# The next chunk's maxima among the up products, down products between features and attention products, layer norm outputs on ScalarE

## The chip, the cores and the metric

The kernel runs on one core of a Trainium2 chip. The metric is the device time of one execution in microseconds. The engines are TensorE (PE, its weight loads PEld), VectorE (DVE), ScalarE (ACT), GpSimd (POOL) and SyncE (SP); each works through its own list of instructions in order and waits on semaphores for the others.

## The reference

One layer of a graph network over 8192 nodes of 512 features: three branches on the normalised input are added to the input, and a second block follows.

```python
xn = layernorm(x)
gnn = segment_sum(w_edge * (xn @ Wg.T)[src], dst)          # 131072 edges, sorted by dst
h = layernorm(xn) * g1 + be1                               # mix branch
q, k, v = split(h @ Wqkv + bqkv)                           # 8 heads of 64
q', k' = exp(q @ Pmat - max), exp(k @ Pmat - max)          # 256 random features a head
att = (q' @ (k'.T @ v)) / (q' @ sum(k'))
x1 = xn + att @ Wproj + bproj
mix = x1 + gelu(layernorm(x1) * g2 + be2 @ W1 + b1) @ W2 + b2
x = x + gnn + mix
out = x + gelu(layernorm(x) @ tril(W1f) + b1f) @ tril(W2f) + b2f
```

The maximum in q' is over the 256 features of one head and one node.

## The kernel before

The kernel has three stages over 16 chunks of 512 nodes (four blocks of 128, index t). The first (to about 1569 us) makes q, k, v and the product kv, and stores q and the graph messages h to memory. The second, the one that the change touches, makes the mix branch chunk by chunk and, in between, the sums over edges. The third (from about 3720 us) is the last block. Matrices are split into a high and a low 16-bit half, and each product is three 16-bit products.

A chunk of the second stage, in TensorE's order before the change:

- **maxima** ("e", L1690): for each t four products (a pair of heads each, 128x512) whose values VectorE reduces to maxima (`nmax`, L1250). VectorE scales them to 16 bits (`nm16`, L1255), TensorE turns them (L1702), ScalarE copies them to `maxT` (L764).
- **down products** of the chunk before ("down" t, L1611, 24 matmuls): for t = 0, 1, 2 they stand between the maxima of t and t + 1. VectorE adds the result to `x1` (`take_down`, L1217), SyncE stores it as y (L472). The product of t = 3 stands behind the projection (to `y3`, stored at L476).
- **features** ("f", L1661, with the maximum subtracted by L1666): eight units of two banks. ScalarE's exponential (L754) frees a bank.
- **attention products** (L1675), divided by VectorE (L1271, L1272), turned ("a", L1683), split by ScalarE (L758) and VectorE (L1278).
- **projection** (L1738, L1744), added to `xnb` (L1196), then layer norm on VectorE (`norm_rows`): statistics, a root by steps of tiny instructions, and four outputs `z2` (L1208). TensorE waits for all four, turns them (L1471), ScalarE (`both`, L746 and L747) and VectorE (L1311) split them into `h2T`.
- **up products** ("up" j = 0 to 7, L1420, 12 matmuls each): ScalarE takes each with two gelus (L746, L747), VectorE makes the low half (L1311) and for odd j adds the input (`add_x`, L1235).

All products named in quotes share four PSUM banks in turn, in the order that `b_orders` writes out: `take` waits until the bank's last use, four places before, has been read.

The sums over edges run in places between these steps (`fill(place)`; `SEG_AT` names the places, `SEG_FULL` the number of sums at each, 40 a chunk; chunk 0 has none, the last one 16 by `SEG_LESS`). One sum is two gathers of 128 rows by GpSimd into a ring of four sums (L643), six matmuls (L1602), an accumulation into one of eight buffers by VectorE (L1175) and the one-hot matrices for the sum two places later (L1164). SyncE frees the buffers in order: for each it loads two numbers (L498, L499) and stores it where they say so (`flush`, L488). Between flushes, at places counted in sums, SyncE also stores y (`store_y`), loads the next q when all features are done (`load_q`, L464), loads the next xn when the projection is taken (`load_xn`, L468) and stores y3.

## Time and profile before

| | us |
|---|---|
| median of 3 runs (4057.29 to 4058.16) | 4057.89 |
| the profiled execution, its own time | 4054.4 |
| its span (first to last instruction) | 4052.3 |
| PE busy | 3530.4 (87%) |
| DVE busy | 2452.8 (61%) |
| POOL busy | 2231.6 (55%) |
| ACT busy | 1240.9 (31%) |
| mean granted TensorE clock | 0.938 |

Times in the rows below are counted from the start of the span. An engine's idle time is given with the operation that ended it (its releaser). The granted clock is a share of full speed, 1.00 being 2.4 GHz and 0.50 being 1.2 GHz.

### The profile page before, as it was taken

The numbers are of one execution on the slowest core, as the hardware profiler recorded it, in microseconds if no ns is written. First come the engines' busy times: TensorE is split into PE (matmuls) and PEld (weight loads), VectorE is DVE, ScalarE is ACT, GpSimd is POOL, SyncE is SP. The second block draws the span as 40 slices with busy tenths as digits, with TensorE's granted clock in tenths as the row PEclk, the third lists the DMA queues.
The fourth block names the chain that finished last, engine by engine and source line by source line (L and its number), as shares of the span: only waits on it lengthen the run. The fifth ranks groups of instructions, "written<-read, shape, count | busy, mean of one in ns | idle before, by whom it ended". The sixth has DMA issues, their size and how long they took to land.

```text
span 4052.3 us, 79927 instructions
## 1 busy us (share of the span) xinstructions
PE 3530.4 (87%) x20598; PEld 1761.5 (43%) x20598; DVE 2452.8 (61%) x5425; ACT 1240.9 (31%) x2222; POOL 2231.6 (55%) x2217
## 2 busy tenths in 40 slices
PE   6299999999999998788888888888988888898899
PEld 2144455544555545344334434443443344344455
DVE  5755555455554544566666666666666666765676
ACT  0233343333333332222212122221212221222676
POOL 1217777777777777556556565565656565552000
PEclk9699999999999997899999999999999999999999
DMA  2211112111111111456556656665666565664353
GB/s 81 78 60 51 52 44 65 45 54 55 44 55 55 54 34 44 156 181 197 185 173 210 184 182 187 199 187 173 207 186 184 181 214 178 186 188 151 128 206 138
DMA packets 244412, 529.89 MB, mean 131 GB/s; under 512 B 78420, under 2 KB 78548, under 8 KB 239512
## 3 DMA queue, kind: packets, MB, share of 16 engines
q0 software_dynamic: 124928, 303.70, 26.0%
q1 hardware_dynamic: 110616, 205.18, 14.3%
q10 hardware_dynamic: 8448, 16.78, 1.2%
q14 instruction: 323, 2.65, 0.2%
q8 instruction: 97, 1.59, 0.2%
HBM read 420.83 MB, written 104.66 MB: 130 GB/s over the span
## 4 chain that ended last, share of the span: by engine, by line
PE 67%; DVE 15%; issue 11%; ACT 3%; DVEq 2%; DMA 2%; SPq 0%; POOL 0%; ACTq 0%; POOLq 0%
PE ps L1420 22%; PE ps L1602 9%; PE ps L1611 7%; PE ps L1514 6%; PE ps L1675 5%; PE ps L1738 3%; PE ps L1661 3%; PE ps L1800 3%; DVE nmax L1250 2%; PE ps L1490 1%; DVE slots L1049 1%; DVE nmax L1106 1%; PE ps L1503 1%; PE ps L1666 1%; DVE arena L1164 1%
## 5 line engine op out<-in xcount | busy, mean ns | idle before, releaser
L643 POOL DMA_INDIRECT arena<-h_d,slots x1152 | 1184.2, 1028 | 860.2 <-PE ps L1602 578.6
L635 POOL DMA_INDIRECT slots_d<-edge x1024 | 1006.5, 983 | 481.5 <-issue 334.3
L1175 DVE SCALAR_TENSOR_TENSOR arena<-arena,keep,ps 128x512 f32<-128x512 f32 x576 | 428.7, 744 | 322.0 <-PE ps L1602 249.5
L1602 PE MATMUL ps<-arena 128*64 128x512 f16 x3456 | 492.7, 404 | 44.0 <-DVE arena L1164 40.1
L1611 PE MATMUL ps<-w_s,arena 128*128 128x512 f16 x1536 | 384.9, 407 | 112.8 <-DVE nmax L1250 108.4
L1420 PE MATMUL ps<-arena 128*128 128x512 f16 x1536 | 364.5, 392 | 30.8 <-ACT arena L724 29.3
L1420 PE MATMUL ps<-arena,w_s 128*128 128x512 f16 x1536 | 356.3, 384 | 26.6 <-DVE arena L1311 26.6
L1164 DVE SCALAR_TENSOR_TENSOR arena<-lane_ids,slots 128x128 f16<-128x128 f32 x1156 | 351.7, 346 | 0.2 <-DVE slots L1323 0.2
L1611 PEld LDWEIGHTS ps<-w_s,arena 128*128 128x128 f16 x1536 | 149.8, 103 | 336.8 <-DVE nmax L1250 124.3
L1602 PEld LDWEIGHTS ps<-arena 128*64 128x64 f16 x3456 | 161.0, 113 | 287.4 <-issue 113.3
L1514 PE MATMUL ps<-arena 128*128 128x65 f32 x2048 | 263.1, 291 | 11.7 <-DVE kv L1069 11.7
L1514 PEld LDWEIGHTS ps<-arena 128*128 128x128 f32 x2048 | 254.1, 206 | 25.0 <-issue 18.0
L1311 DVE TENSOR_TENSOR arena<-arena 128x512 f16<-128x512 f32 x192 | 132.6, 691 | 194.2 <-ACT arena L747 194.1
L1420 PEld LDWEIGHTS ps<-arena 128*128 128x128 f16 x1536 | 147.9, 101 | 226.9 <-ACT arena L724 39.1
L1675 PEld LDWEIGHTS ps<-kv,arena 128*128 128x128 f32 x2048 | 235.4, 193 | 19.4 <-ACT arena L754 18.5
L1420 PEld LDWEIGHTS ps<-arena,w_s 128*128 128x128 f16 x1536 | 142.2, 99 | 232.6 <-issue 46.9
L1675 PE MATMUL ps<-kv,arena 128*128 128x65 f32 x2048 | 242.6, 277 | 0.0
L1049 DVE TENSOR_REDUCE slots<-ps 128x4 f32<-128x512 f32 x256 | 175.2, 684 | 104.0 <-PE ps L1503 99.1
L724 ACT ACTIVATE arena<-ps,nmax 128x256 f32<-128x256 f32 x512 | 196.6, 479 | 119.6 <-DVE nmax L1106 119.5
L1106 DVE TENSOR_REDUCE nmax<-ps 128x2 f32<-128x512 f32 x256 | 161.4, 682 | 108.9 <-PE ps L1490 108.9
L754 ACT ACTIVATE arena<-ps 128x512 f32<-128x512 f32 x256 | 138.6, 595 | 244.8 <-PE ps L1666 244.8
L1420 PE MATMUL ps<-arena,slots 128*128 128x512 f16 x768 | 183.6, 390 | 28.7 <-ACT arena L724 28.7
(228 smaller groups left out, 4508.6 us busy)
## 6 DMA issues: line engine op xcount, KB each, us to landing
arena<-h_d,slots POOLq DMA_INDIRECT x1152
arena<-qT_d SPq DMA_DIRECT2D x17, 1024.0 KB
arena<-xn_d SPq DMA_DIRECT2D x17, 1024.0 KB, 6.2
agg_d<-arena SPq DMA_DIRECT2D x129, 128.0 KB
arena<-in_x SPq DMA_DIRECT2D x16, 1024.0 KB
xn_d<-arena SPq DMA_DIRECT2D x16, 1024.0 KB, 4.5
qT_d<-arena SPq DMA_DIRECT2D x16, 1024.0 KB
h_d<-arena SPq DMA_DIRECT2D x16, 1024.0 KB, 4.4
```

What stands on the lines that cost most here:

```text
L635: pool.indirect_dma_start(out=slots_d, out_offset=bass.IndirectOffsetOnAxis(ap=addr[:, c:c + 1], axis=0), in_=rec[:, c, :], in_offset=None ...
L643: pool.indirect_dma_start(out=ring[:, gr % GS, t, :], out_offset=None, in_=h_d, in_offset=bass.IndirectOffsetOnAxis(ap=slots[:, gr * GT + ...
L724: ins = a.activation(kp[:, h % 2, t, e * NF:(e + 1) * NF], mm_bank(MM_A["e", m])[:, e * NF:(e + 1) * NF], ACT.Exp, bias=nmax[:, m, e:e + 1])
L1049: vec.tensor_reduce(pos[:, r * SORT_COLS:(r + 1) * SORT_COLS], ps[:, RANK_BANK, :].rearrange("p (b c) -> p c b", c=SORT_COLS), X, ALU.max)\
L1106: vec.tensor_reduce(nmax[:, m, :], mm_bank(MM_A["e", m]).rearrange("p (e f) -> p e f", e=2), X, ALU.max, negate=True).then_inc(max_made, 1)
L1164: last = vec.scalar_tensor_tensor(oh[:, b * SUP + t, :, :], lane_ids[:, :].unsqueeze(1).broadcast_to([P, 2, LANES]), slots[:, bass.ds(c, 1 ...
L1175: vec.scalar_tensor_tensor(acc[:, k % AR, :], acc[:, (k - 1) % AR, :], keep[:, bass.ds(s, 1)], ps[:, SEG0 + k % 2, :], ALU.mult, ALU.add). ...
L1420: ins = mm(bank, lhs[p], rhs[q], start=start and c == 0, stop=c == n - 1)
L1514: ins = mm(ps[:, KV_BANK, r * VW:(r + 1) * VW], kp[:, h % 2, t // 2 * 2 + e, f:f + P], v[:, t, 2 * h + e, :], start=t == 0, stop=t == NT - 1)
L1602: ins = mm(ps[u * LANES:(u + 1) * LANES, SEG0 + k % 2, :], oh[:, k % 2 * SUP + u, p, :], ring[:, gr % GS, k % GSUP * SUP + u, q * D:(q + 1 ...
L1611: ins = mm(bank, gT[:, p, j, t * P:(t + 1) * P], w2_s[:, q, j, :], start=j == 0 and c == 0, stop=j == JB - 1 and c == len(PARTS) - 1)
L1675: ins = mm(att_out[:, t // 2, t % 2 * 2 + e, :], qpT[h % 2][:, 2 * f + e, t * P:(t + 1) * P], kv[:, 2 * h + e, f, :], start=f == 0, stop=f ...
```

## The change

- The maxima of chunk i + 1 are made during chunk i: after each of the up products 0 to 3 come four maximum products, and their turns come after up 1 to up 4. VectorE's reductions stand behind its subtraction for the same up product. Chunk 0's maxima are made ahead of the loop. The last chunk makes none (an order of its own, `MM_BL`).
- The down products 0, 1 and 2 of the chunk before stand behind feature 1, behind attention product 0 and behind attention product 1. With them move VectorE's `take_down` and, to behind the third, the addition of the projection's bias to `xnb`.
- The four layer norm outputs are made by ScalarE as x times rstd plus shift; VectorE makes shift = -mean times rstd.
- ScalarE's wait for the last low half of the chunk before stands ahead of exponential 4, not 0.
- The sums over edges are spread anew: none behind up 0 to 3, two behind up 4 to 7, up to three at a place. SyncE's code is the same, but its places are counted in sums: it stores y after 16 flushed buffers of a chunk (before: 8), loads q after 16 and loads xn after 24 (both as before).

```diff
-def b_orders(first):
-    mm = []
-    for t in range(NT):
-        mm += [("e", PAIRS * t + h) for h in range(PAIRS)]
-        if not first and t < NT - 1:
-            mm.append(("down", t))
+def b_orders(first=False, last=False):
     feature = lambda *units: [("f", 2 * u + e) for u in units for e in range(2)]
-    mm += feature(0, 1, 2, 3, 4) + [("a", 0)] + feature(5, 6) + [("a", 1)] + feature(7) + [("a", 2), ("a", 3)] + some("proj")
-    if not first:
-        mm.append(("down", NT - 1))
-    return order_of(mm + some("up", JB))
-MM_B1 = b_orders(True)
-MM_B = b_orders(False)
+    down = lambda t: [] if first else [("down", t)]
+    mm = feature(0, 1) + down(0) + feature(2, 3) + down(1) + feature(4) + [("a", 0)] + feature(5) + down(2)
+    mm += feature(6) + [("a", 1)] + feature(7) + [("a", 2), ("a", 3)] + some("proj") + down(3)
+    for j in range(JB):
+        mm.append(("up", j))
+        if j < NT and not last:
+            mm += [("e", PAIRS * j + h) for h in range(PAIRS)]
+    return order_of(mm)
+MM_B1 = b_orders(first=True)
+MM_B = b_orders()
+MM_BL = b_orders(last=True)
 HL_BT = order_of(some("att") + some("h") + some("up", JB))
 HL_B = len(HL_BT)
-MM_B0 = CHUNKS * len(MM_A)
+MM_B0 = CHUNKS * len(MM_A) + MS
...
-SEG_AT = ("d0 m0 d1 m1 d2 m2 m3 x f1 f3 n0 f4 f5 n1 f6 f7 n2 n3 p y h0 h1 h2 h3 u0 u1 u2 u3 u4 u5 u6 u7").split()
-SEG_FULL = (2, 1, 2, 1, 2, 1, 2, 1, 1, 1, 1, 1, 1, 1, 1, 1, 2, 2, 2, 2) + (1,) * (KB + JB)
-SEG_LESS = (0, 1, 0, 1, 0, 1, 1, 0, 1, 1, 1, 1, 1, 1, 1, 1, 2, 2, 0, 0) + (0,) * (KB + JB)
+SEG_AT = ("d0 m0 f3 n0 d1 m1 f4 f5 n1 d2 m2 f6 f7 n2 n3 p y h0 h1 h2 h3 u0 u1 u2 u3 u4 u5 u6 u7").split()
+SEG_FULL = (2, 3, 1, 2, 2, 2, 1, 1, 2, 1, 3, 1, 1, 2, 2, 2, 2, 0, 1, 0, 1, 0, 0, 0, 0, 2, 2, 2, 2)
+SEG_LESS = (1,) * 15 + (0, 1) + (0,) * (KB + JB)
...
+            def max_row(i, t):
+                act.wait_ge(mt_full, i * NT + (t + 1))
+                a.activation(maxT[:, t * P:(t + 1) * P], ps[:, TR0 + t % 2, t * P:(t + 1) * P], ACT.Copy)\
+                    .then_inc(mt_made, 1)
+            def b_chunk(i, last=False):
                 first = isinstance(i, int) and i == 0
-                for t in range(NT):
-                    act.wait_ge(mt_full, i * NT + (t + 1))
-                    a.activation(maxT[:, t * P:(t + 1) * P], ps[:, TR0 + t % 2, t * P:(t + 1) * P], ACT.Copy)\
-                        .then_inc(mt_made, 1)
-                if not first:
-                    hold(act, lo_made, b_val(i - 1, ("up", JB - 1)))
                 for u in range(FU):
+                    if u == 4 and not first:
+                        hold(act, lo_made, b_val(i - 1, ("up", JB - 1)))
                     feature_exp(i, u)
                     if u in (9, 13):
                         att_high(i, (u - 9) // 4)
...
+                hold(act, rows_made, i + 1)
+                for t in range(NT):
+                    a.activation(z2[:, t, :], x1[:, t, :], ACT.Identity, bias=shift[:, t:t + 1], scale=rstd[:, t:t + 1])\
+                        .then_inc(z2_made, 1)
...
+                    if 1 <= j <= NT and not last:
+                        max_row(i + 1, j - 1)
+            for t in range(NT):
+                max_row(0, t)
...
-                for t in range(NT):
-                    vec.tensor_scalar(z2[:, t, :], x1[:, t, :], mv[:, t, 0:1], rstd[:, t:t + 1], ALU.subtract, ALU.mult)\
-                        .then_inc(z2_made, 1)
+                vec.scalar_tensor_tensor(shift[:, :], mv[:, :, 0], -1.0, rstd[:, :], ALU.mult, ALU.mult)\
+                    .then_inc(rows_made, 1)
...
+            def maxima_b(i, t, value, bank):
+                for h in range(PAIRS):
+                    m = PAIRS * t + h
+                    dve.wait_ge(mm_full, value(("e", m)))
+                    vec.tensor_reduce(nmax[:, m, :], bank(("e", m)).rearrange("p (e f) -> p e f", e=2),
+                                      X, ALU.max, negate=True).then_inc(max_made, 1)
+                if t >= 2:
+                    hold(dve, mt_full, i * NT + (t - 1))
+                hold(dve, max_made, i * MS + (CHUNKS * MS + PAIRS * (t + 1)))
+                vec.tensor_scalar(nm16[:, t % 2, :, 0:HEADS],
+                                  nmax[:, PAIRS * t:PAIRS * (t + 1), :].rearrange("p h e -> p (h e)").unsqueeze(1)
+                                  .broadcast_to([P, 4, HEADS]), 1.0 / MAX_SCALE, None, ALU.mult).then_inc(nm_made, 1)
...
-                for t in range(NT):
-                    for h in range(PAIRS):
-                        m = PAIRS * t + h
-                        dve.wait_ge(mm_full, mm_b(i, ("e", m)))
-                        vec.tensor_reduce(nmax[:, m, :], bank_b(i, ("e", m)).rearrange("p (e f) -> p e f", e=2),
-                                          X, ALU.max, negate=True).then_inc(max_made, 1)
-                    if t >= 2:
-                        hold(dve, mt_full, i * NT + (t - 1))
-                    hold(dve, max_made, i * MS + (CHUNKS * MS + PAIRS * (t + 1)))
-                    vec.tensor_scalar(nm16[:, t % 2, :, 0:HEADS],
-                                      nmax[:, PAIRS * t:PAIRS * (t + 1), :].rearrange("p h e -> p (h e)").unsqueeze(1)
-                                      .broadcast_to([P, 4, HEADS]), 1.0 / MAX_SCALE, None, ALU.mult).then_inc(nm_made, 1)
-                    if t < NT - 1:
-                        fill(f"d{t}")
-                        if not first:
-                            take_down(i - 1, t)
-                    fill(f"m{t}")
-                fill("x")
-                hold(dve, xnb_loaded, i * 16 + 16)
-                vec.tensor_tensor(xnb, xnb, brow[:, 0, :].unsqueeze(1).broadcast_to([P, NT, D]), ALU.add)\
-                    .then_inc(xb_made, 1)
...
+                def down_step(t):
+                    fill(f"d{t}")
+                    if not first:
+                        take_down(i - 1, t)
+                    fill(f"m{t}")
+                down_step(0)
                 fill("f3")
                 divide(0)
                 fill("n0")
+                down_step(1)
                 fill("f4")
                 att_low(0)
                 fill("f5")
                 divide(1)
                 fill("n1")
+                down_step(2)
+                hold(dve, xnb_loaded, i * 16 + 16)
+                vec.tensor_tensor(xnb, xnb, brow[:, 0, :].unsqueeze(1).broadcast_to([P, NT, D]), ALU.add)\
+                    .then_inc(xb_made, 1)
                 fill("f6")
...
+                        if part == "up" and k < NT and not ends:
+                            maxima_b(i + 1, k, lambda key: mm_b(i, key), lambda key: bank_b(i, key))
...
+                maxima_b(0, t, lambda key: CHUNKS * len(MM_A) + (key[1] + 1), lambda key: mm_bank(key[1]))
...
+            def max_product(m, bank):
+                t, h = divmod(m, PAIRS)
+                mm(bank, qTb[:, 0, h, t * P:(t + 1) * P], pbd[:, 0, :], start=True, stop=True).then_inc(mm_full, 1)
+            def max_turn(i, t):
+                pe.wait_ge(nm_made, i * NT + (t + 1))
+                if t >= 2:
+                    pe.wait_ge(mt_made, i * NT + (t - 1))
+                mm(ps[:, TR0 + t % 2, t * P:(t + 1) * P], nm16[:, t % 2, :, :].rearrange("p g r -> p (g r)"), ident16,
+                   start=True, stop=True).then_inc(mt_full, 1)
...
-                pe.wait_ge(qb_loaded, i * 16 + 16)
-                for t in range(NT):
-                    for h in range(PAIRS):
-                        bank, = take(("e", PAIRS * t + h))
-                        mm(bank, qTb[:, 0, h, t * P:(t + 1) * P], pbd[:, 0, :], start=True, stop=True).then_inc(mm_full, 1)
-                    if t < NT - 1:
-                        if not first:
-                            if t == 0:
-                                pe.wait_ge(lo_made, b_val(i - 1, ("up", JB - 1)))
-                            down(i - 1, t, take(("down", t))[0], lambda: fill(f"d{t}"))
-                        else:
-                            fill(f"d{t}")
+                def down_step(t):
+                    if first:
+                        fill(f"d{t}")
+                    else:
+                        if t == 0:
+                            pe.wait_ge(lo_made, b_val(i - 1, ("up", JB - 1)))
+                        down(i - 1, t, take(("down", t))[0], lambda: fill(f"d{t}"))
                     fill(f"m{t}")
-                    pe.wait_ge(nm_made, i * NT + (t + 1))
-                    if t >= 2:
-                        pe.wait_ge(mt_made, i * NT + (t - 1))
-                    mm(ps[:, TR0 + t % 2, t * P:(t + 1) * P], nm16[:, t % 2, :, :].rearrange("p g r -> p (g r)"), ident16,
-                       start=True, stop=True).then_inc(mt_full, 1)
-                fill("x")
                 feature(0)
                 feature(1)
-                fill("f1")
+                down_step(0)
                 feature(2)
                 feature(3)
                 fill("f3")
                 att_product(0)
                 fill("n0")
+                down_step(1)
                 feature(4)
...
+                    if j < NT and not last:
+                        if j == 0:
+                            pe.wait_ge(qb_loaded, i * 16 + 32)
+                        for h in range(PAIRS):
+                            m = PAIRS * j + h
+                            max_product(m, take(("e", m))[0])
+                    if 1 <= j <= NT and not last:
+                        max_turn(i + 1, j - 1)
                     fill(f"u{j}")
+            pe.wait_ge(qb_loaded, 16)
+            for t in range(NT):
+                for h in range(PAIRS):
+                    m = PAIRS * t + h
+                    if m >= MMB:
+                        pe.wait_ge(max_made, CHUNKS * MS + (m + 1 - MMB))
+                    max_product(m, mm_bank(m))
+                max_turn(0, t)
```

## Rows read from the trace of the kernel before

**Rows 1.** The page: busy time by engine; the gathers' group of section 5.

```profile
PE 3530.4 (87%) x20598; PEld 1761.5 (43%) x20598; DVE 2452.8 (61%) x5425; ACT 1240.9 (31%) x2222; POOL 2231.6 (55%) x2217
...
L643 POOL DMA_INDIRECT arena<-h_d,slots x1152 | 1184.2, 1028 | 860.2 <-PE ps L1602 578.6
```

**Rows 2.** Timeline of PE: start us, us, engine, line, out<-in xcount [idle before <-releaser].

```profile
1808.93 1.05 PE L1690 MATMUL ps<-pbd,arena 128*128 128x512 f16 x4
...
2092.03 1.05 PE L1690 MATMUL ps<-pbd,arena 128*128 128x512 f16 x4
...
2231.87 1.05 PE L1690 MATMUL ps<-pbd,arena 128*128 128x512 f16 x4
...
3634.86 1.05 PE L1690 MATMUL ps<-pbd,arena 128*128 128x512 f16 x4
```

**Rows 3.** Timeline of PE, the head of a chunk, 2097 to 2136 us.

```profile
2097.70 5.30 PE L1611 MATMUL ps<-w_s,arena 128*128 128x512 f16 x12 [4.63 <-DVE nmax L1250]
...
2104.58 2.76 PE L1611 MATMUL ps<-w_s,arena 128*128 128x512 f16 x12
...
2110.58 2.76 PE L1611 MATMUL ps<-w_s,arena 128*128 128x512 f16 x12 [1.45 <-DVE nmax L1250]
...
2132.78 0.23 PE L1702 MATMUL ps<-arena 128*128 128x128 f16 x1 [1.89 <-DVE arena L1255]
...
2134.40 1.49 PE L1602 MATMUL ps<-arena 128*64 128x512 f16 x6 [1.39 <-DVE arena L1164]
```

**Rows 4.** Busy time by windows: PE, PEld, DVE, ACT, POOL, granted clock, DMA share, GB/s.

```profile
2098.00:2104.00 6.00, 6.00 (x20) 2.08 (x20) 1.62 (x4) 0.00 (x0) 0.00 (x0) 0.55 0.06 15
...
2134.00:2138.00 4.00, 3.60 (x18) 0.95 (x20) 3.18 (x9) 0.84 (x2) 3.08 (x4) 0.57 0.94 290
```

**Rows 5.** Timeline of DVE at the head of a chunk.

```profile
2096.96 2.48 DVE L1250 TENSOR_REDUCE nmax<-ps 128x2 f32<-128x512 f32 x4 [1.70 <-issue]
```

**Rows 6.** Timeline of DVE, POOL and PE around the layer norm's outputs.

```profile
2052.02 1.91 DVE L1208 TENSOR_SCALAR arena<-arena,mv,rstd 128x512 f32<-128x512 f32 x4 [0.15 <-DVE rstd L995]
...
2053.53 1.22 POOL L643 DMA_INDIRECT arena<-h_d,slots  x1 [2.16 <-issue]
...
2053.99 0.42 PEld L1471 LDWEIGHTS ps<-ident,arena 128*128 128x128 f32 x4 [4.21 <-DVE arena L1208]
```

**Rows 7.** Timeline of PE, ACT and DVE at one up product.

```profile
2064.26 2.76 PE L1420 MATMUL ps<-arena,w_s 128*128 128x512 f16 x12 [1.55 <-DVE arena L1311]
...
2067.06 0.69 ACT L746 ACTIVATE arena<-ps,b1c 128x512 f32<-128x512 f32 x1 [2.88 <-PE ps L1420]
...
2067.65 0.68 ACT L747 ACTIVATE arena<-ps,b1c 128x512 f16<-128x512 f32 x1
...
2068.47 0.69 DVE L1311 TENSOR_TENSOR arena<-arena 128x512 f16<-128x512 f32 x1 [0.58 <-ACT arena L747]
```

**Rows 8.** Timeline of ACT: the table load ahead of a chunk's exponentials.

```profile
2133.34 1.28 ACT L754 ACT_TABLE_LOAD   x1
```

**Rows 9.** Timeline of ACT in the first stage: four Identity passes of 128x512.

```profile
497.37 2.92 ACT L692 ACTIVATE arena<-arena,shift,nr 128x512 f32<-128x512 f32 x4
```

**Rows 10.** Timelines of POOL, SP and PE: two sums that waited for gathers.

```profile
1843.05 0.95 POOL L643 DMA_INDIRECT arena<-h_d,slots  x1 [0.30 <-issue]
...
1847.62 0.42 SPq L472 DMA_DIRECT2D y_d<-arena  x1
...
1848.05 0.94 POOL L643 DMA_INDIRECT arena<-h_d,slots  x1 [0.30 <-issue]
...
1848.07 0.84 PE L1602 MATMUL ps<-arena 128*64 128x512 f16 x6 [1.18 <-DMA arena<-h_d,slots]
...
1856.02 0.84 PE L1602 MATMUL ps<-arena 128*64 128x512 f16 x6 [0.43 <-DMA arena<-h_d,slots]
```

**Rows 11.** Chain that ended last, in order of time: SyncE between two saved accumulators.

```profile
2161.68 0.28 SPq L498
...
2164.09 0.27 SPq L498
```

41 lines of the change are left out of this document (25 added, 16 removed).

## Prediction

> **What bounds the kernel now.** I read the page's busy shares first: TensorE is busy 87% of the span, VectorE 61%, GpSimd 55% [rows 1]. The change touches only the middle stage, 16 chunks from about 1569 to 3720 us, so that is the stretch to price. The first maximum product of a chunk starts at 1808.93 and, thirteen chunks later, at 3634.86 [rows 2]: 1825.93 / 13 = 140.46 us a chunk. A quiet chunk runs from 2092.03 to 2231.87, 139.84 us. In its TensorE timeline I looked for idle time. At the chunk's start TensorE stops for 4.63 us before the first down product, then 1.45 before the second and nearly the same before the third (two holes, 2.8), 1.89 before the last turn of the maxima and 1.39 before the segment sum after it [rows 3], 10.7 us in all. The clock adds to it: from 2098 to 2104 the granted clock is 0.55 and from 2134 to 2138 it is 0.57 [rows 4], mostly the 1.2 GHz level, right behind those holes. 0.55 over 6.0 us is 5.4 us at the lower level, half of it lost, 2.7; 0.57 over 4 us with 3.60 busy loses 1.5. That the same 12 matmuls take 5.30 us at 2097.70 and 2.76 at 2104.58 [rows 3] says the same. So the maxima at the head of a chunk cost 10.7 + 4.2 = 14.9 us beyond their work. The waits are for VectorE: its four reductions take 2.48 us a quarter, the first ones after a loop turn of 1.70 us [rows 5]. The second hole is the layer norm: TensorE waits 3.73 us for its outputs [rows 6].
>
> **The maxima among the up products.** The 14.9 us go. A chain comes back for each of the first four up products. Counted from the start of one at 2064.26 [rows 7]: its ScalarE pair starts at 2.80, the second of the pair ends at 3.39 + 0.68 = 4.07; VectorE's subtraction starts at 4.21 and holds it until about 4.82. Only then can it reduce the first maximum product (0.68, four in 2.48), to 5.50, and the next up product needs that product's bank: there are four banks, and four maximum products stand between two ups. With 0.06 to pass the release on, start to start is 5.56 us, and four times that 22.24. TensorE's own work in it is four ups of 2.70, 16 maximum products of 0.225 and 0.3 for turns, 14.7, so 7.55 us are idle, in holes of about 0.65 and 1.1 us. The last four ups carry two segment sums each; there VectorE's work (0.61, two steps of 1.2, at times 0.6) fits under TensorE's 2.70 + 1.42.
>
> **The head of the chunk afterwards.** ScalarE ends its last gelu 4.07 us after up 7's start, then turns its loop, which the trace does not show for it: I take VectorE's 1.70 (bounds 0, if it fetches ahead, and 3). Then come the exponential's table load, 1.28, so far hidden under a wait [rows 8], and one exponential, 0.60. Down product 0 wants that bank; TensorE gets there after two segment sums and two features, 1.42 + 2.16 after up 7's end. That leaves 1.5 us of wait. At m0 and m2 three segment sums stand in a row, and the third needs the one-hot that VectorE makes after the first: a step starts 1.30 after its sum and takes 0.66 + 0.61, against the 1.42 of two sums, so 1.2 us, twice. Against that, 23 segment sums that stood alone (0.77) become 8 and the others lie in pairs at 0.71: 0.9 saved.
>
> **Layer norm outputs on ScalarE.** VectorE's four take 1.91 us from 2052.02 [rows 6]. In their place stand one small product (0.16, and 0.15 to hand over) and four Identity passes; the same form takes 2.92 for four in the first stage [rows 9]. The transposes start 1.3 later. In exchange VectorE is free for down 3's result and the segments, and two segment sums stand among the transposes, not four; ScalarE's pairs at 1.36 set the pace, and up 0 starts 7.1 after the first transpose where it is 10.27 now. The two sums (1.45) are paid elsewhere: 1.3 - 3.17 + 1.45 = -0.4. A longer hole ahead (5.0 us) may keep the slow clock longer, +0.4. I take 0. The sum so far: 139.84 - 14.9 + 7.55 + 1.5 + 2.4 - 0.9 = 135.5 us a chunk.
>
> **What the moved segment sums meet.** This term decides. No sum stands in the first four ups now, so from up 4 to place n2 TensorE asks for 32. Before the 32nd it has four ups (10.8), eight features (8.6), three downs (16.2), three attention products of 3.72, two turns (1.2), 31 sums (22.5) and 3.9 of the waits above: it would be there 74.4 us after up 4's start. Each sum eats two gathers of GpSimd, 0.95 each with 0.30 between them [rows 10]: 2.50 a sum, or 2.66 by the page's mean of 1028 ns [rows 1]. The ring holds four sums' rows, so 28 pairs are issued in that stretch, the first one 1.66 after the first sum, which starts at 2.77. The 32nd sum's rows land at 2.77 + 1.66 + 27 x 2.50 + 1.25 + landing. Landing: a sum that waited for its rows ran at 1848.07, its second gather issued at 1843.05, 5.0 us; another ran at 1856.02, its second issued at 1848.05 just behind a store of y at 1847.62, 8.0 us [rows 10]. So the rows are there at 78.2 at best (2.50 and 5.0) and at 85.5 at worst (2.66 and 8.0): 3.8 to 11.1 us late. Which landing applies is set by SyncE's moved steps: the store of y now waits for down 2 and for 16 saved accumulators and stands directly ahead of the load of the next q, so 768 and 1024 KB are issued together about when TensorE nears n2. I take the common pitch and the disturbed landing, 3.8 + 3.0 = 6.8. A chunk is then 142.3 us, 1.8 over 140.46, in 14 chunk lengths +25. The ends add 2: chunk 0's layer norm has nothing beside it (1.3), and the last chunk, with few sums, about breaks even.
>
> The profiled execution took 4054.4 (span 4052.3, 2.1 around it); the runs' median is 3.5 higher. 4054.4 + 27 + 3.5 = **4085 us**.
>
> **A rule of the Trainium skill.** One gather has a gap of 2.16 us instead of 0.30 ahead of it, ended at 2053.53, during VectorE's four layer norm outputs [rows 6]. The Trainium skill, GPSIMD Engine Reference, in the table that opens it, has GpSimd share its SBUF interfaces with VectorE and suffer from VectorE's 2-port modes; the row agrees. With those outputs gone the pair comes 1.9 us earlier. The ring has slack there, so this is worth 0 in the sum; were the chain of gathers unbroken over the whole chunk, it would be at most 15 x 1.9 = 28 us, and the time 4057.
>
> **Rivals.** (a) The gathers keep their best pace and the two transfers miss them: 3.8 late, 139.3 a chunk, 14 x -1.16 + 2 = -14, **4044**. For it: most gathers of the trace follow at 1.25. It decides below 4.8 us of lateness. (b) The gathers do not bind: 135.5, 14 x -4.96 + 2 = -67, **3990**; it needs a landing near 1 us, against [rows 10]. (c) The clock falls among the up products or in the gather waits. For it: holes of 1.89 and 1.39 close together were followed by 0.57 [rows 3, 4], and the ups will have 1.75 us of holes in each 5.56. Against it: a hole of 1.45 before a long product was not. Two such falls a chunk at 1.5 us: +42, **4127**. The Trainium skill, TensorE: Matmul & The Clock Gate, section HAM oscillation, warns of long idle gaps alone; by it the short holes keep 2.4 GHz and this rival is worth nothing. (d) SyncE: saving one accumulator repeats every 2.4 us [rows 11], more with a store, eight accumulators are all the slack, and 32 sums in 75 us leave 2.35 a sum. If it ends after the gathers, some 1.5 us a chunk more: **4106**.
>
> **Chances.** The forecast 0.38 (25 us to either side), (a) 0.24, (b) 0.08, (c) 0.20, (d) 0.10. A measurement can tell about 0.2%, 8 us, from no change. Faster are (b), most of (a) and the low edge of the forecast's spread, 0.33; same 0.14; slower 0.53. The range leaves out (b) and the far end of (c): 4008 to 4132.
>
> **What would show it.** Right: up starts 5.56 apart for four and about 4.1 for four; idle time of TensorE ahead of segment sums put down to the gathers' landing, 5 to 9 us a chunk; four outputs in 2.9 us on ScalarE; GpSimd without a hole from up 4 to n2; no slow clock at down 0. Wrong: gather waits under 4.8 us a chunk, ups over 6 us apart, or VectorE held by SyncE.

## The result, and the profile after

| | before | after |
|---|---|---|
| median in the same session, us | 4057.59 | 4180.76 (4169.35 to 4192.79) |
| ratio, with its 95% interval | 1 | 1.0307 (1.0275 to 1.034) |
| profiled execution, us | 4054.4 | 4169.35 |

The change costs 3.1%. The forecast was 4085 with a range up to 4132: the sign was right, the size is outside. In the page of the changed kernel TensorE is busy for as long as before, in a longer span:

```profile
PE 3520.1 (84%) x20598; PEld 1805.0 (43%) x20598; DVE 2429.6 (58%) x5377; ACT 1285.1 (31%) x2286; POOL 2191.7 (53%) x2217
...
L648 POOL DMA_INDIRECT arena<-h_d,slots x1152 | 1144.6, 994 | 1027.6 <-PE ps L1624 727.6
```

GpSimd's gathers got a little shorter (994 ns against 1028, [rows 1]), yet its idle time ahead of them rose from 860 to 1028 us, and what it waits for is TensorE, which frees the ring's buffers. The chunk length comes from the first maximum product of a chunk, as in [rows 2] (timeline of PE; since the change it stands behind up product 0 of the chunk before):

```profile
1637.42 0.81 PE L1641 MATMUL ps<-pbd,arena 128*128 128x512 f16 x3
...
3722.91 0.81 PE L1641 MATMUL ps<-pbd,arena 128*128 128x512 f16 x3
```

Fourteen chunks lie between: 148.96 us each against 140.46, 8.5 us more; 14 x 8.5 = 119 is nearly the whole difference (115 between the two profiled executions, 123 between the medians). The groups of TensorE by line between 1680 and 3640 us (busy us, mean ns, then idle time before them and its releasers) say what it consists of. After:

```profile
L1624 PE MATMUL ps<-arena 128*64 128x512 f16 x3156 | 444.8, 404 | 162.5 <-DMA arena<-h_d,slots 122.7 <-DVE arena L1179 30.3 <-DVE arena L1190 8.1
L1442 PE MATMUL ps<-arena,w_s 128*128 128x512 f16 x1248 | 293.6, 386 | 79.6 <-DVE nmax L1256 52.4 <-DVE arena L1329 27.2
L1633 PE MATMUL ps<-w_s,arena 128*128 128x512 f16 x1265 | 289.2, 380 | 3.0 <-DVE arena L1211 3.0
L1711 PE MATMUL ps<-kv,arena 128*128 128x65 f32 x1696 | 225.3, 297 | 0.0
...
L1697 PE MATMUL ps<-arena,pbd 64*128 64x512 f16 x636 | 87.9, 382 | 0.0
L1641 PE MATMUL ps<-pbd,arena 128*128 128x512 f16 x208 | 62.4, 382 | 37.0 <-ACT arena L752 37.0
L1493 PE MATMUL ps<-ident,arena 128*128 128x128 f32 x208 | 46.9, 396 | 65.6 <-ACT arena L782 65.3 <-ACT arena L752 0.2
...
L1719 PE MATMUL ps<-ident,arena 128*128 128x128 f32 x208 | 40.4, 325 | 0.0
```

Before, the same view and window:

```profile
L1602 PE MATMUL ps<-arena 128*64 128x512 f16 x3360 | 479.7, 405 | 44.0 <-DVE arena L1164 40.1 <-DMA arena<-h_d,slots 3.4 <-issue 0.2
L1611 PE MATMUL ps<-w_s,arena 128*128 128x512 f16 x1338 | 338.9, 409 | 106.0 <-DVE nmax L1250 102.8 <-DVE arena L1196 3.2
L1420 PE MATMUL ps<-arena,w_s 128*128 128x512 f16 x1344 | 309.5, 380 | 21.8 <-DVE arena L1311 21.8
L1675 PE MATMUL ps<-kv,arena 128*128 128x65 f32 x1792 | 210.6, 276 | 0.0
L1661 PE MATMUL ps<-arena,pbd 64*128 64x512 f16 x672 | 104.1, 420 | 0.0
...
L1471 PE MATMUL ps<-ident,arena 128*128 128x128 f32 x224 | 45.0, 334 | 52.2 <-DVE arena L1208 52.2
...
L1683 PE MATMUL ps<-ident,arena 128*128 128x128 f32 x224 | 36.7, 286 | 0.0
L1702 PE MATMUL ps<-arena 128*128 128x128 f16 x56 | 12.8, 229 | 24.4 <-DVE arena L1255 24.4
```

A chunk has 40 sums of 6 matmuls, so 3360 are 14.0 chunks and 3156 are 13.15. All idle time of these groups is 248.4 us before, 17.7 a chunk, and 347.7 after, 26.4 a chunk. The waits at the head of the chunk (L1250, L1255) are gone; in their place stand waits of the sums for their gathered rows (122.7 us, 9.3 a chunk, 0.2 before), of the up and maxima products (116.6, 8.9 a chunk, 1.6 before) and for the layer norm (5.0 a chunk, 3.7 before). The difference of 8.7 is the chunk's 8.5. So TensorE's work takes as long as before, clock included. The mean duration of one matmul shows where the slow clock went: the down products fell from 409 to 380 ns and the features from 420 to 382, what the slow clock at the chunk's head had cost, but the attention products rose from 276 to 297 ns, their transposes (L1683, now L1719) from 286 to 325 and the layer norm's transposes from 334 to 396. For the attention products, one look at a longer gather wait shows why (timeline of PE, then the window's row, with the granted clock third from its end):

```profile
2328.38 1.49 PE L1624 MATMUL ps<-arena 128*64 128x512 f16 x6 [6.20 <-DMA arena<-h_d,slots]
...
2330.71 6.93 PE L1711 MATMUL ps<-kv,arena 128*128 128x65 f32 x32
```

```profile
2326.00:2340.00 14.00, 11.62 (x54) 8.96 (x54) 3.35 (x7) 0.60 (x1) 3.26 (x5) 0.51 0.46 166
```

After 6.20 us without rows, the granted clock is 0.51, nearly all at the 1.2 GHz level, and an attention product, 3.79 us long at 2277.20, takes 6.93. Of the 49 that the timeline of this window shows whole, six took 6.9 us; before the change none of 53 did. The up products stand exactly where the forecast put them, 5.56 apart, and those behind the first keep the full clock (timeline, and the window's row with 1.00):

```profile
2224.61 2.76 PE L1442 MATMUL ps<-arena,w_s 128*128 128x512 f16 x12 [1.05 <-DVE nmax L1256]
...
2230.17 2.76 PE L1442 MATMUL ps<-arena,w_s 128*128 128x512 f16 x12 [0.99 <-DVE nmax L1256]
```

```profile
2224.00:2244.00 20.00, 14.27 (x64) 5.90 (x64) 13.58 (x25) 4.63 (x9) 0.00 (x0) 1.00 0.00 0
```

The layer norm of the chunk stands just ahead (timeline of PE; then of ACT):

```profile
2209.67 1.97 PE L1493 MATMUL ps<-ident,arena 128*128 128x128 f32 x8 [5.03 <-ACT arena L782]
...
2217.67 4.14 PE L1442 MATMUL ps<-arena,w_s 128*128 128x512 f16 x12 [2.51 <-DVE arena L1329]
```

```profile
2206.68 2.93 ACT L782 ACTIVATE arena<-arena,shift,rstd 128x512 f32<-128x512 f32 x4 [21.00 <-DVE shift L1222]
```

The four passes take 2.93 us, as the first stage's form had said [rows 9], and up 0 follows 8.00 us after the first transpose. It takes 4.14 us instead of 2.76, behind two holes (granted clock 0.67 from 2217.6 to 2222). The timeline of POOL has the cause of the gather waits:

```profile
2245.70 1.32 POOL L648 DMA_INDIRECT arena<-h_d,slots  x1 [26.68 <-PE ps L1624]
...
2251.50 0.94 POOL L648 DMA_INDIRECT arena<-h_d,slots  x1 [0.30 <-issue]
...
2319.10 0.94 POOL L648 DMA_INDIRECT arena<-h_d,slots  x1 [0.30 <-issue]
```

GpSimd stands for 26.68 us with four full buffers, because no sum stands in the first four up products. That is the supply of ten sums, a quarter of the chunk, and it can't be laid by. Then it issues gather after gather, two a sum, and can't catch up before the end of the attention products. In eleven chunks of the middle stage such a run is 62 to 66 gathers long, at 2.58 to 2.64 us a pair.

The long wait of 6.20 has a second part. The gather issued at 2319.10 is the last one that this sum needed, and it landed 9.3 us later; gathers behind the shorter waits of this chunk landed after 3.9 to 4.7. Just ahead of it SyncE had issued its store of y and its load of q, 768 and 1024 KB (timeline of SP):

```profile
2317.55 0.42 SPq L477 DMA_DIRECT2D y_d<-arena  x1
2318.26 0.37 SPq L469 DMA_DIRECT2D arena<-qT_d  x1
```

The nine gather waits of over 3 us in the middle stage all begin within 12 us behind this pair of transfers, and 51.9 of the 122.7 us end within 16 us behind the store.

### The profile page after: what moved, and what is told of

It is laid out like the page before. It is cut to its first block, busy times and chain, and to the rows that moved or that the text cites. A ratio compares the mean times of both kernels' runs of the same rounds, so it can differ in the third digit from the quotient of the medians.

```text
span 4167.6 us, 80194 instructions
## 1 busy us (share of the span) xinstructions
PE 3520.1 (84%) x20598; PEld 1805.0 (43%) x20598; DVE 2429.6 (58%) x5377; ACT 1285.1 (31%) x2286; POOL 2191.7 (53%) x2217
## 4 chain that ended last, share of the span: by engine, by line
PE 56%; issue 14%; DVE 12%; DMA 7%; ACT 5%; POOL 3%; DVEq 2%; SPq 1%; ACTq 0%; POOLq 0%
PE ps L1442 21%; PE ps L1624 6%; PE ps L1536 6%; DMA arena<-h_d,slots 6%; PE ps L1711 4%; POOL arena L648 3%; PE ps L1766 3%; PE ps L1633 3%; PE ps L1844 3%; ACT arena L752 2%; PE ps L1459 1%; PE ps L1512 1%; PE ps L1697 1%; DVE nmax L1256 1%; DVE slots L1064 1%
## 5 line engine op out<-in xcount | busy, mean ns | idle before, releaser
L648 POOL DMA_INDIRECT arena<-h_d,slots x1152 | 1144.6, 994 | 1027.6 <-PE ps L1624 727.6
L1190 DVE SCALAR_TENSOR_TENSOR arena<-arena,keep,ps 128x512 f32<-128x512 f32 x576 | 428.6, 744 | 399.6 <-PE ps L1624 308.8
L1633 PE MATMUL ps<-w_s,arena 128*128 128x512 f16 x1536 | 349.9, 380 | 5.2 <-DVE arena L1211 3.2
L1624 PEld LDWEIGHTS ps<-arena 128*64 128x64 f16 x3456 | 170.5, 112 | 417.4 <-issue 214.2
L1711 PEld LDWEIGHTS ps<-kv,arena 128*128 128x128 f32 x2048 | 263.9, 212 | 19.2 <-ACT arena L759 17.7
L1711 PE MATMUL ps<-kv,arena 128*128 128x65 f32 x2048 | 270.4, 296 | 0.0
L751 ACT ACTIVATE arena<-ps,b1c 128x512 f32<-128x512 f32 x128 | 88.0, 687 | 420.6 <-PE ps L1442 420.6
```

The costliest lines, as they stand in the source:

```text
L648: pool.indirect_dma_start(out=ring[:, gr % GS, t, :], out_offset=None, in_=h_d, in_offset=bass.IndirectOffsetOnAxis(ap=slots[:, gr * GT + ...
L1190: vec.scalar_tensor_tensor(acc[:, k % AR, :], acc[:, (k - 1) % AR, :], keep[:, bass.ds(s, 1)], ps[:, SEG0 + k % 2, :], ALU.mult, ALU.add). ...
L1624: ins = mm(ps[u * LANES:(u + 1) * LANES, SEG0 + k % 2, :], oh[:, k % 2 * SUP + u, p, :], ring[:, gr % GS, k % GSUP * SUP + u, q * D:(q + 1 ...
L1633: ins = mm(bank, gT[:, p, j, t * P:(t + 1) * P], w2_s[:, q, j, :], start=j == 0 and c == 0, stop=j == JB - 1 and c == len(PARTS) - 1)
L1711: ins = mm(att_out[:, t // 2, t % 2 * 2 + e, :], qpT[h % 2][:, 2 * f + e, t * P:(t + 1) * P], kv[:, 2 * h + e, f, :], start=f == 0, stop=f ...
```

## The experiments

Four theories. **G**: the gathers' supply in the dense stretch sets the chunk. **S**: SyncE's storing of accumulators holds VectorE and through it the sums. **L**: the layer norm on ScalarE costs by itself. **C**: the chain of the up products costs what was added. Each kernel has its own ratio to the kernel before, run on the same chip (its medians there were 4050.73, 4051.96 and 4045.93); the changed kernel's is 1.0307. Kernels 5 and 7 were run twice each, the others four times or more.

**1. Layer norm outputs on ScalarE, alone.** Edit, on the kernel before (VectorE's product for `shift` and the semaphores are left out here):

```diff
-                    vec.tensor_scalar(z2[:, t, :], x1[:, t, :], mv[:, t, 0:1], rstd[:, t:t + 1], ALU.subtract, ALU.mult)
...
+                    a.activation(z2[:, t, :], x1[:, t, :], ACT.Identity, bias=shift[:, t:t + 1], scale=rstd[:, t:t + 1])
...
```

> The kernel before with one part of the change alone: the four layer norm outputs of each middle-stage chunk on ScalarE (scale and bias) instead of VectorE, and the small product of mean and rstd that they need. Theory L (the norm's turn costs by itself: in the changed kernel TensorE waits 5.0 us a chunk at the first transpose against 3.7 before): slower than before by 1.3 us x 16 = 21 us, up to 30 with slow clock behind the longer hole, so 4078 to 4090. The prediction on record took this part at 0: 4058 within 4. If only the lighter VectorE counted, it would be faster by up to 5.

Measured: 4096.24, ratio 1.010 (1.006 to 1.014), some 40 us, above the expected range. The wait at the first transposes is 65.3 us over 13 chunks, 5.0 each, as in the changed kernel. The rest shows at the next chunk's head, where TensorE's wait ahead of the down products rose from 7.3 to 8.4 us a chunk and the features' mean from 420 to 461 ns. The row of the transposes:

```profile
L1474 PE MATMUL ps<-ident,arena 128*128 128x128 f32 x208 | 45.1, 354 | 65.3 <-ACT arena L776 65.3
```

**2. The changed kernel with these outputs back on VectorE.** Edit 1 reversed.

> The changed kernel with the layer norm outputs back on VectorE. Theory L: 4181 less 21 to 35, so 4146 to 4160. Theory G (the gathers' supply in the dense stretch from u4 to n3 sets the chunk, so what is won in the norm hole is handed to later gather waits): less than 10 us won, 4171 to 4181.

Measured: 4173.89, ratio 1.0306 (1.0266 to 1.0347), nothing won. The hole did shrink to 48.5 us (3.7 a chunk), and the gathers' 123.4 us in 13.25 chunks stayed 9.3 a chunk:

```profile
L1621 PE MATMUL ps<-arena 128*64 128x512 f16 x3180 | 450.2, 405 | 170.7 <-DMA arena<-h_d,slots 123.4 <-DVE arena L1175 31.6 <-DVE arena L1186 14.7
...
L1490 PE MATMUL ps<-ident,arena 128*128 128x128 f32 x208 | 43.2, 373 | 49.0 <-DVE arena L1219 48.5 <-ACT arena L752 0.4
```

A part that costs 1% alone costs nothing within the change: something else ends last there, as G says.

**3 and 4. Sums back among the up products**, with the layer norm on ScalarE (3) and on VectorE (4). Edit, on the changed kernel:

```diff
-SEG_FULL = (2, 3, 1, 2, 2, 2, 1, 1, 2, 1, 3, 1, 1, 2, 2, 2, 2, 0, 1, 0, 1, 0, 0, 0, 0, 2, 2, 2, 2)
+SEG_FULL = (2, 2, 1, 2, 2, 2, 1, 1, 1, 2, 2, 1, 1, 2, 2, 2, 2, 0, 1, 0, 1, 1, 1, 1, 1, 2, 2, 1, 1)
```

> The changed kernel with another plan of the places of its 34 segment sums per chunk and nothing else: one sum in each of u0 to u3 (the holes of the up chain, where TensorE waits on ScalarE and VectorE anyway), one instead of two in u6 and u7, and two instead of three in m0 and m2. Theory G (gathers issued one pair per 5.0 us by GpSimd are what the dense stretch waits for, 9.25 us of TensorE waits a chunk): the supply gets four sums' time, 10 us, more; the waits of 9.25 fall to 0 to 3, and with half of each added up product hidden in the chain: less 80 to 130 us, so 4050 to 4100. Theory S (VectorE held back by SyncE's storing of accumulators, which lags 18 to 26 us): the same sums in the same time, a gain of at most 40 us, 4140 or more. Theory C (the up chain of 5.56 us a product is the loss, the gathers only fill it): the added sums make the ups longer by 1.2 each and win nothing: 4170 to 4190.

> Both: the plan of sums spread over the up products, and the layer norm outputs on VectorE. Theories G and L together: 4020 to 4080, near or below the kernel before (4058). If the two parts add up (no wait handed on), its gain over the changed kernel is the sum of the other two kernels' gains within 10 us; if the one hides the other, it is that of the larger alone.

Measured: 4070.93, ratio 1.0045 (1.0024 to 1.0065), and 4060.18, ratio 1.0016 (0.9988 to 1.0044). Moving five sums of forty (a chunk has 40, not the 34 that the expectation names), four of them to ups 0 to 3, wins 2.6 points of 3.1; both times are within the expected ranges. TensorE's groups of kernel 3:

```profile
L1624 PE MATMUL ps<-arena 128*64 128x512 f16 x3300 | 465.0, 403 | 98.2 <-DMA arena<-h_d,slots 75.7 <-DVE arena L1179 13.8 <-DVE arena L1190 7.6
...
L1442 PE MATMUL ps<-arena,w_s 128*128 128x512 f16 x1260 | 299.9, 389 | 46.9 <-DVE arena L1329 30.4 <-DVE nmax L1256 16.5
```

The gather waits are 5.5 us a chunk (3300 matmuls, 13.75 chunks), more than the 0 to 3 expected, and the wait for L1256 falls from 4.0 to 1.3 a chunk, for the sum fills the chain's hole. C alone (nothing won) and S (40 us at most) are out.

**5 and 6. One gather for each sum**, on the changed kernel (5) and on the kernel before (6, the control). Half of the gathered rows are left out. Edit, the same in both:

```diff
-                for t in range(GT):
+                for t in range(1):
                     pool.indirect_dma_start(
...
-                                 ring[:, gr % GS, k % GSUP * SUP + u, q * D:(q + 1) * D],
+                                 ring[:, gr % GS, k % GSUP * SUP, q * D:(q + 1) * D],
```

> The changed kernel in which GpSimd issues one gather for each segment sum instead of two, and both halves of the sum read the rows of that one: half of the gathered rows are left out, so the edge sums are those of half of the edges taken twice. Nothing else is changed (same matmuls, same one-hot tables, same stores). Theory G (the supply of gathers sets the chunk): a sum is then fed in 1.25 us instead of 2.50, the 9.25 us of TensorE waits for gathers per chunk go, and with them what stood behind: 4181 less 110 to 150, so 4030 to 4070. Theory S (SyncE's storing holds VectorE, and the sums wait behind it): less than 40 us, above 4140. The residue over 4058 would be what the up chain and the layer norm cost by themselves.

> The control for the run with one gather per sum: the kernel before with the same cut (one gather for each segment sum, both halves of the sum read its rows; half of the gathered rows are left out). Theory G: in the kernel before the gathers bind nothing (3.4 us of TensorE waits in the middle stage), so it stays within 0 to 15 us of 4052: 4037 to 4052. The changed kernel with this cut took 4008, so the moved maxima and down products are then worth 30 to 45 us by themselves, 2 to 3 us a chunk. If fewer transfers quicken everything else (less contention), it would fall well below 4030, and the changed order would be worth nothing.

Measured: 4008.49, ratio 0.990 (0.9857 to 0.9942), and 4034.73, ratio 0.9973 (0.9958 to 0.9989). Kernel 5 is faster than expected (4030 to 4070), kernel 6 just below its range. With the supply doubled, the changed order is faster than the old one under the same cut by 26 us, 0.7% by the ratios. Groups and window of kernel 5:

```profile
L1624 PE MATMUL ps<-arena 128*64 128x512 f16 x3408 | 453.8, 392 | 53.6 <-DVE arena L1179 51.3 <-DMA arena<-h_d,slots 1.3
L1442 PE MATMUL ps<-arena,w_s 128*128 128x512 f16 x1344 | 323.9, 393 | 88.6 <-DVE nmax L1256 56.5 <-DVE arena L1329 32.2
...
L1711 PE MATMUL ps<-kv,arena 128*128 128x65 f32 x1856 | 218.2, 276 | 0.0
```

```profile
1680.00:3640.00 1960.00, 1697.40 (x10333) 816.40 (x10332) 1281.89 (x2834) 469.14 (x765) 586.60 (x569) 0.97 0.39 115
```

The gather waits are gone (1.3 us in all), the attention products are back at 276 ns, and the granted clock is 0.97. In the same window it is 0.95 before and after and 0.94 in the control:

```profile
1680.00:3640.00 1960.00, 1711.52 (x10130) 786.28 (x10130) 1291.00 (x2841) 427.67 (x700) 1153.52 (x1120) 0.95 0.62 189
```

```profile
1680.00:3640.00 1960.00, 1613.05 (x9513) 787.67 (x9514) 1189.47 (x2623) 434.14 (x706) 1044.63 (x1053) 0.95 0.58 177
```

```profile
1680.00:3640.00 1960.00, 1715.31 (x10128) 788.27 (x10125) 1289.94 (x2837) 427.68 (x701) 583.26 (x558) 0.94 0.38 114
```

So the relief of the clock that the forecast counted on is real, and the gather waits took most of it back. Not all: without them the layer norm's transposes still have a mean of 389 ns (334 before) and the up products 393 (380 before). This edit halves the transfers along with GpSimd's gathers, so it shows that the supply binds, and not whether its pace or its landing does.

**7. SyncE without the stores of accumulators.** Its store of y and its loads of q and xn stay. Edit, on the changed kernel:

```diff
-                        up = sp.value_load(block_of[0:1, 0, bass.ds(s, 1)], min_val=0, max_val=2 * BLOCKS - 1)
-                        down = sp.value_load(block_of[0:1, 1, bass.ds(s, 1)], min_val=0, max_val=2 * BLOCKS - 1)
-                        for u, flagged in ((0, up), (1, down)):
...
                         sp.sem_inc(acc_saved, 1)
```

> The changed kernel without the storing of the accumulators: SyncE only counts the sums on (its two value loads, four branches and the store of 128 KB where a block ends are left out, and the array of edge sums is filled once by a copy of x, so that the second part of the output is not the edge sums). Theory S: VectorE's waits for the accumulators (71 us in the middle stage) set the sums, which fall behind: less 70 us or more, 4110 or less. Theory G: SyncE's lag of 18 to 26 us is absorbed by the eight accumulators, and the gathers stay as late: less than 30 us, 4150 to 4180.

Measured: 4165.9, ratio 1.0288 (1.0244 to 1.0333). VectorE's group of the accumulators (kernel 7, then the changed kernel) loses its wait for SyncE, 70.8 us to 1.3:

```profile
L1183 DVE SCALAR_TENSOR_TENSOR arena<-arena,keep,ps 128x512 f32<-128x512 f32 x528 | 393.3, 745 | 333.3 <-PE ps L1617 309.6 <-issue 19.1 <-SPq L504 1.3
```

```profile
L1190 DVE SCALAR_TENSOR_TENSOR arena<-arena,keep,ps 128x512 f32<-128x512 f32 x527 | 392.1, 744 | 363.2 <-PE ps L1624 276.7 <-SPq L511 70.8 <-issue 12.9
```

TensorE's waits for gathers stay at 117.9 us in 13.2 chunks, 8.9 each. A wait that vanishes whole and gives 0.2 points of 3.1 was not the one that ended last. S is out, as far as it means these stores.

**8. The kernel before with a denser plan.** Its order of products is untouched:

```diff
-SEG_FULL = (2, 1, 2, 1, 2, 1, 2, 1, 1, 1, 1, 1, 1, 1, 1, 1, 2, 2, 2, 2) + (1,) * (KB + JB)
+SEG_FULL = (2, 2, 2, 2, 2, 2, 2, 2, 2, 1, 1, 1, 1, 1, 1, 1, 2, 2, 2, 2) + (0, 1, 0, 1, 0, 0, 0, 0, 2, 1, 1, 1)
```

> The kernel before, with its order of products, and only the plan of the sums changed toward that of the changed kernel: none in h0, h2, u0 to u3, and two instead of one in m0, m1, m2, x, f1 and u4. Theory G: the loss comes from sums packed closer than one per 2.5 us and needs neither the moved maxima nor the moved down products. In the kernel before the stretch from the last up products to n3 then holds 30 sums in about 75 us, right at the supply of 2.5 us each: waits for gathers rise from 0.2 us a chunk to 2 to 6, 4058 plus 30 to 90. If the plan doesn't matter without the moved products, it stays within 10 us.

Measured: 4159.61, ratio 1.0276 (1.0241 to 1.0311), 108 us more, beyond the expected 30 to 90. A dense plan costs about as much without the moved products as the whole change does with them. It is not the same plan and not the same loss:

```profile
L1602 PE MATMUL ps<-arena 128*64 128x512 f16 x3198 | 454.4, 411 | 133.5 <-DMA arena<-h_d,slots 69.2 <-DVE arena L1164 60.7 <-DVE arena L1175 2.0
L1611 PE MATMUL ps<-w_s,arena 128*128 128x512 f16 x1273 | 328.0, 415 | 118.2 <-DVE nmax L1250 115.3 <-DVE arena L1196 3.0
```

```profile
1680.00:3640.00 1960.00, 1636.64 (x9561) 765.15 (x9560) 1227.33 (x2688) 401.96 (x662) 1067.55 (x1063) 0.91 0.59 179
```

Only 5.2 us a chunk are gather waits here; the one-hot wait rose from 2.9 to 4.6, the clock fell to 0.91, and the head's waits grew (8.6 a chunk, 7.3 before). Of the 69.2 us of gather waits 65.1 end within 16 us behind SyncE's store of y, which this kernel makes in its old place.

**9. Idle matmuls in the norm hole**, on kernel 4:

```diff
+                warm, = take(("up", 0))
+                for _ in range(14):
+                    mm(warm, wproj_s[:, 0, 0, 0:P], wproj_s[:, 0, 0, :], start=True, stop=True)
                 pe.wait_ge(z2_made, i * NT + NT)
```

> The version with the spread sums and the layer norm outputs on VectorE (4060), with 14 idle matmuls of 128x512 f16 (3.0 us at full clock) in the norm hole, in which TensorE waits 4.1 us a chunk, into a free bank that the first up product then overwrites. Theory W (the granted clock falls behind the norm hole, and what follows it runs at 1.2 GHz for 3.4 to 17 us): half-clock time in the middle stage falls from 297 us to under 150, which gives back half of the difference: less 50 to 80 us, 3980 to 4010. Against it: the drop comes from the lighter activity of the whole chunk (small matmuls, waits for the chain), or at half clock the filler lasts 6 us and outlasts the hole: 4060 or above.

Measured: 4114.07, ratio 1.015 (1.0112 to 1.0187): 54 us worse than kernel 4, where W expected 3980 to 4010. The transposes' mean fell to 283 ns (369 in kernel 4, whose work it otherwise shares) and their waits from 57.3 to 12.6 us, but gather waits rose to 105.1 us (7.8 a chunk against 6.7), and a new idle time appeared ahead of the first features, put down to issue, that no other kernel has:

```profile
L1621 PE MATMUL ps<-arena 128*64 128x512 f16 x3246 | 451.5, 400 | 128.1 <-DMA arena<-h_d,slots 105.1 <-DVE arena L1175 16.1 <-DVE arena L1186 5.6
...
L1694 PE MATMUL ps<-arena,pbd 64*128 64x512 f16 x660 | 98.2, 406 | 35.7 <-issue 35.7
...
L1490 PE MATMUL ps<-ident,arena 128*128 128x128 f32 x208 | 31.3, 283 | 16.8 <-DVE arena L1219 12.6 <-ACT arena L752 4.2
```

Theory W fails as a way to win time: it quickens the stretch behind the hole (the granted clock of the middle stage rose from 0.92 to 0.94), and the fillers, the later gathers and the loop turn of 2.7 us take more. What this turn is stays open.

**10. Twelve sums between h0 and u7, one each**, on kernel 4:

```diff
-SEG_FULL = (2, 2, 1, 2, 2, 2, 1, 1, 1, 2, 2, 1, 1, 2, 2, 2, 2, 0, 1, 0, 1, 1, 1, 1, 1, 2, 2, 1, 1)
+SEG_FULL = (2, 2, 1, 2, 2, 2, 1, 1, 1, 2, 2, 1, 1, 2, 2, 2, 2) + (1,) * 12
```

> The changed kernel with the layer norm outputs on VectorE and a plan of the sums in which h0 to h3 and u0 to u7 have one each, as in the kernel before (12 sums from h0 to u7 instead of the 10 of the changed kernel and the 12 of the spread version, where two were doubled in u4 and u5). Between h0 and u7 GpSimd can then fill its four buffers again, and the stretch from d0 to n3 (24 sums, 60 us of supply in some 62 us) starts with them full. Theory G: the waits for gathers, 6.5 us a chunk in the spread version, fall to 0 to 3: 4060 less 30 to 60, 4000 to 4030. If the 24 sums up to n3 are by themselves more than the supply allows, the waits stay above 5 and the time at 4050 to 4070.

Measured: 4070.28, ratio 1.0074 (1.0046 to 1.0102), no better than kernel 4. The gather waits stay at 94.1 us in 13.83 chunks, 6.8 each. More supply ahead of the 24 sums between d0 and n3 does not help. The kernel before has 24 sums there too, but with the maxima and their holes among them. Of the 94.1 us, 65.3 end within 16 us behind the store of y, with its nine longest (3.3 to 7.6 us) all directly behind that store and the load of q, so two readings are left: too many sums there, or SyncE's two transfers in their midst. No run has fewer sums there, and none moves these transfers.

**11. Maxima products over seven up products**, two or three behind each, on kernel 10:

```diff
+E_COUNT = (3, 3, 2, 2, 2, 2, 2, 0)
...
-        if j < NT and not last:
-            mm += [("e", PAIRS * j + h) for h in range(PAIRS)]
+        if not last:
+            mm += [("e", m) for m in E_UP[j]]
```

> The version of the run before this one, with the 16 maxima products of the next chunk spread over u0 to u6 (3, 3, 2, 2, 2, 2, 2) instead of four behind each of u0 to u3; each tile's transposed maxima follow the up product behind its fourth. Theory C (the chain of up product, ScalarE's gelu, four reductions on VectorE and the next up product sets 5.56 us per product; in the run with one gather per sum 9.2 us a chunk of TensorE waits were left there): with two or three reductions a product, u0 to u7 take less: waits of the up products and maxima products fall from 5.4 us a chunk to under 2, so 30 to 60 us less than the run before this one, if the gathers don't take it back. If they do (the same sums in less time), the waits move to the sums in n2 and n3 and less than 15 us is won.

Measured: 3999.72 (3995.66 to 4005.31), ratio 0.9878 (0.9853 to 0.9903): faster than both kernels, and 1.2% below the kernel before. It wins 71 us over kernel 10, where C expected 30 to 60. Groups and timeline of PE:

```profile
L1629 PE MATMUL ps<-arena 128*64 128x512 f16 x3410 | 496.3, 412 | 117.6 <-DMA arena<-h_d,slots 90.2 <-DVE arena L1181 19.2 <-DVE arena L1192 6.7
...
L1447 PE MATMUL ps<-arena,w_s 128*128 128x512 f16 x1344 | 309.5, 380 | 25.2 <-DVE arena L1334 25.2
```

```profile
2055.45 2.76 PE L1447 MATMUL ps<-arena,w_s 128*128 128x512 f16 x12
...
2059.57 2.76 PE L1447 MATMUL ps<-arena,w_s 128*128 128x512 f16 x12
...
2063.52 2.76 PE L1447 MATMUL ps<-arena,w_s 128*128 128x512 f16 x12
```

The up products start 3.9 to 4.1 us apart, not 5.56, with no wait but that at the first. Here C counts, once the sums are spread. The gather waits are still 6.4 us a chunk (62.7 of their 90.3 us behind the store of y), so more is to be had there.

## Why the prediction was right or wrong

**Right.** The idle time: +7.55 us a chunk were forecast, +8.85 with the 1.3 of the layer norm's hole that the forecast set off against other savings; measured are +8.7. The pitch of 5.56 is exact. The gathers bind. VectorE's wait for SyncE does not end last, so rival (d) falls by kernel 7. Rival (b) needed the gather waits to vanish, and only kernel 5 did that; there the moved products are worth 26 us against the control, not 67. That the sum came so near is partly luck: its terms missed by up to 2.3 us each and made up for one another.

**The step that failed: the clock's relief.** The forecast took 4.2 us of slow clock off each chunk together with the holes at its head. The holes went; the slow clock only moved. Busy time per chunk, from the rows above: down products 24.3 to 21.9 and features 7.4 to 6.6 us, a relief of 3.2 where it was forecast. But attention products went from 15.0 to 17.0, their transposes from 2.6 to 3.1, the layer norm's transposes from 3.2 to 3.6 and ups from 22.1 to 22.6, 3.3 in all. Over the whole chunk TensorE was busy for 122.8 us before (140.46 - 17.7) and for 122.6 after, where the forecast's clock and its 0.9 for paired sums ask for 5.1 less. That is 4.9 of the 6.7 us a chunk by which the forecast was short. The forecast priced a gather wait at its idle time alone, while the wait of 6.20 was followed by a clock of 0.51. In kernel 5, without these waits, the attention products are back at their 276 ns; that part is shown. The slow transposes and ups are not the gather waits' doing, since they stay slow there, and their cause is open: kernel 2, with the old hole of 3.7 us, still has 373 and 390 ns. Rival (c) named the ups and the gather waits as places where the clock may fall. At the gather waits it did. At the ups it was up 0 alone, three times in thirteen chunks (4.14 us in the chunk shown), and not the ups between the maxima. The Trainium skill, TensorE: Matmul & The Clock Gate, section HAM oscillation, describes waits for transfers that start each burst cold; the row with 6.20 agrees. Its next section, on micro-idles while PSUM banks are cycled, would have the up chain lose the clock too; holes of 0.7 and 1.0 in each 5.56 us left ups 1 to 3 at 2.76 us in every chunk of the middle stage here.

**A term too small: the gathers, 6.8 forecast, 9.1 more measured (9.3 against 0.2).** Both of its parts were short. The pace was taken as 2.50 us a sum and was 2.58 to 2.64: the 56th gather of the dense stretch was issued at 2319.10, 73.4 us after the first, where the forecast has 68.75. The landing was taken as 8.0 us, and this one took 9.3. And it is not one wait but several: six of over 0.3 us in that chunk, 10.2 us together.

**The reading of [rows 6] was wrong.** The gap of 2.16 us ahead of a gather was put down to VectorE's outputs, by the rule of the Trainium skill, GPSIMD Engine Reference, on the SBUF interfaces shared with VectorE. In the changed kernel the same gather in the count, the 222nd, has the same gap while ScalarE makes these outputs (timeline of POOL):

```profile
2051.84 0.95 POOL L648 DMA_INDIRECT arena<-h_d,slots  x1 [2.16 <-issue]
```

In the kernel before, in the changed one and in kernels 2 to 4, 7, 8, 10 and 11 all gaps of over 0.9 us without a releaser (but the first gather's) stand ahead of gathers 222, 330, 438 or others at a multiple of 108 from these. What makes them is open. The worth of 0 given to the rule was right: kernel 2, with the outputs back on VectorE, has the same 9.3 us a chunk of gather waits.

**Smaller ones.** There was no wait at down 0 (1.5 forecast): ScalarE's table load began at 2259.00, 0.02 us after its last gelu and not 1.70, and ended before the first feature product. The one-hot waits fell from 2.9 to 2.3 a chunk, where 2.9 - 1.39 + 2.4 = 3.9 was expected. The sums wait 0.6 more for L1190. The layer norm's 0 is right within the change (kernel 2) and wrong by itself: 1% (kernel 1); its hole added 1.3 of idle time. And the sum began from a quiet chunk of 139.84, where the mean is 140.46, 0.6 too low. Together: 4.9 busy, 2.3 + 1.3 + 0.6 - 1.5 - 1.6 = 1.1 idle and 0.6 for the start are 6.6 of the 6.7 us.

**What the change lacks.** Most of the 3.1% is the plan of the sums: with five of them put back it is 0.4 (kernel 3) or 0.2 (kernel 4, the layer norm on VectorE). But the moved products win nothing by that alone: kernels 4 and 10 have them, with all the work and an even plan, and are 0.2% and 0.7% slower than the kernel before. They win with half of the gathers (kernel 5), or once the maxima are spread over seven ups (kernel 11). Untested is the third part of the change, the store of y directly ahead of the load of q in the middle of the dense stretch; the gather waits stand behind it in each of these kernels.

## What to carry to other kernels

Work that is fed by a steady, shallow supply has to be placed at the supply's pitch. A stretch without it is lost supply once the buffers are full, and the stretch that makes up for it waits. Count, for each stretch, what is asked for against what pitch times time can bring, before moving anything out of it. Look also for what else moves data there: the longest waits stood behind two large transfers of another engine. And price a wait on TensorE with the clock behind it, not by its idle time alone; a saving at one place is worth nothing while a later wait still absorbs it.

## What was not expected of the hardware

- Slow clock that moved instead of going: the granted clock of the middle stage is 0.95 before and after the head's holes went, and 0.97 only without gather waits.
- Holes of about 1.7 us in each 5.56 us of the up chain left the clock at full speed, 2.76 us a product, in the changed kernel; in kernel 5 two of the second products ran slow, 4.45 us, behind a first one that did.
- GpSimd's pair of gathers took 2.50 us at best and 2.58 to 2.64 in long runs. A gather landed about 4 us after its issue, and 9.3 us behind 1.8 MB of other transfers.
- Idle time of up to 2.16 us stood ahead of certain gathers, 108 or a multiple of it apart, in nine kernels at the same places in the count.
- Halving the transferred rows (189 to 114 GB/s) quickened the kernel before by only 0.27%.
- Fourteen more matmuls in TensorE's loop body came with 2.7 us of idle time a chunk at the loop's turn, with no releaser in the trace.
